# Last two experts of each token tile in a row, last norm in halves, one residual on GpSimd

## The chip, the cores and the metric

The kernel runs on all 8 cores of one Trainium2 chip, each core on one sequence of the batch with the same program. The metric is the device time in microseconds (us) of the slowest core. In the profile the span of a core is the time from its first to its last instruction.

## What is computed

A transformer block on x of shape (8, 1024, 256), float32. Attention with 16 heads of 16 comes first; then a mixture of experts, which the change touches:

```python
x = x + layernorm(attention(layernorm(x)))      # causal, 16 heads
n = layernorm(x)
scores = sigmoid(n @ gate_w.T)                  # 16 experts
inds = top_k(scores + expert_bias, 8)
combine = 2.826 * picked scores / their sum     # 0 for the 8 others
y = sum_e combine[:, e] * ((silu(n @ w_gate[e].T) * (n @ w_up[e].T)) @ w_down[e].T)
y = y + the same form with the shared weights, weight 1
x = x + layernorm(y)                            # layernorm: (v - mean) / sqrt(var + 1e-5)
```

Every core computes all 16 experts for all of its tokens and weights them by `combine`.

## The kernel before, in words

A core's 1024 tokens are two tiles (`NT` = 2) of 512, each of four subtiles (`SUB`) of 128 tokens. Each float32 product is three products of a high and a low part (`three_products`, L270 to L277). Two lists made ahead, `ATTENTION` (L133) and `EXPERTS` (L232), give the order of the steps, and each engine walks both lists and does its share of each step, in order, behind semaphore waits.

The experts are 34 passes, one for each of 17 weight sets `w` (0 is the shared one, `NW` = 17) and each tile `t`, in the order `ORDER` (L236): w 0 to 3 of tile 0, the same of tile 1, and then w = 4 to 16, each for tile 0 and then for tile 1. In words, of pass n:

- `products` (TensorE, L1233): gate and up products in two halves k, 24 matmuls of 512 columns, into banks 0 to 3.
- `hidden`: ScalarE's tanh of each half (L1039), VectorE's `gate` (L802: two operations for each half at L807 and L809), ScalarE's rounding (L1043), VectorE's low part (L813).
- `down` (TensorE, L1247): 24 matmuls of 256 columns into the pair of banks `ps_y(t)` (L431: banks 4 and 5 for tile 0, 6 and 7 for tile 1), two subtiles to a bank; it waits for hidden's low part (`s_hl`) and for VectorE to have summed what was in the banks (`s_acc`, `uses(n)`). VectorE's `accumulate` (L816) adds the product times `combine` to `y` (L829, four sums of 128x256).
- In the list, the products of pass n + 1 stand ahead of down n, so TensorE covers the hidden work of one pass with the products of the next. For the last pass nothing does.

GpSimd splits the weights of later experts into high and low parts (`split`, L662), in a ring of four sets behind the last pass that uses the old set.

A norm (class `Norm`, L280) is: `bn_stats` of each subtile on VectorE (L297), `join` (L300: four `bn_aggr` at L303), `root` on GpSimd (L306 to L314: variance plus epsilon, minus the mean, the power -1/2, shift = minus mean times that), and then `apply` on ScalarE (L316 to L320) or `apply_beside` on GpSimd (L322, L326). There are four: `n_x` before attention, `n_z` after it, `n_x1` before the experts, `n_y` behind them. ScalarE applies `n_x`, `n_z` and `n_y`, GpSimd `n_x1`. `n_z` and `n_x1` of tile 0 lie inside the attention, those of tile 1 among the first expert passes.

When the last set of a tile is summed (pass 32 for tile 0, 33 for tile 1), VectorE takes the moments of `y` (L832), GpSimd its root (L696). Behind the last down come the steps `finish` 0 and 1: ScalarE applies the norm into `xn` (L1047), VectorE adds it to `x` subtile by subtile (L930), and SP stores each half tile (L601 to L606), all counted by one semaphore `s_ob`:

```python
for half in range(2 * NT):
    t, subs = half // 2, slice(half % 2 * SUB // 2, (half % 2 + 1) * SUB // 2)
    sp.wait_ge(s_ob, SUB // 2 * (half + 1))
```

Of the kernel before, what the change touches and what calls it, by code (L numbers as in the profile page):

```python
# [7 lines left out]
ALU = mybir.AluOpType  # L8
# [9 lines left out]
P = 128  # L18
# [213 lines left out]
def experts_schedule():  # L232
# [3 lines left out]
    order = [(w, t) for t in range(NT) for w in range(WBUF)] + [(w, t) for w in range(WBUF, NW) for t in range(NT)]  # L236
# [10 lines left out]
    for n in range(4, len(order)):  # L247
        if n + 1 < len(order):
            steps += hidden(n + 1)
        steps.append(("down", n))  # L250
    steps += [("finish", t) for t in range(NT)]
# [28 lines left out]
class Norm:  # L280


    def __init__(self, sb, sem, name, exponent):
# [5 lines left out]
        self.exponent = exponent  # L289
        self.stats, self.aggr, self.power, self.shift, self.done = (  # L290
            sem(f"{name}_{k}") for k in ("stats", "aggr", "power", "shift", "done"))
# [8 lines left out]
    def join(self, dve, t):  # L300
        dve.wait_ge(self.stats, SUB * (t + 1))
        for s in range(SUB):
            last = dve.bn_aggr(self.mv[:, t, s], self.st[:, t, s])  # L303
        last.then_inc(self.aggr, 1)

    def root(self, pool, t):  # L306
        pool.wait_ge(self.aggr, t + 1)
        pool.tensor_scalar(self.sh[:, t], self.mv[:, t, :, 1], EPS, None, ALU.add).then_inc(self.power, 1)
        pool.tensor_scalar(self.ng[:, t], self.mv[:, t, :, 0], -1.0, None, ALU.mult).then_inc(self.power, 1)
        pool.wait_ge(self.power, 3 * t + 2)  # L310
        pool.tensor_tensor(self.rs[:, t], self.sh[:, t], self.exponent[:].broadcast_to((P, SUB)), ALU.pow
                           ).then_inc(self.power, 1)
        pool.wait_ge(self.power, 3 * t + 3)
        pool.tensor_tensor(self.sh[:, t], self.ng[:, t], self.rs[:, t], ALU.mult).then_inc(self.shift, 1)  # L314

    def apply(self, act, t, src, dst):  # L316
        act.wait_ge(self.shift, t + 1)
        for s in range(SUB):
            act.activation(dst(s), src(s), ACT.Identity, bias=self.sh[:, t, s:s + 1], scale=self.rs[:, t, s:s + 1]  # L319
# [10 lines left out]
def build(nc, x_in, w1_in, b1c_in, b1v_in, w2_in, gate_in, ebias_in, w_in, ident_in, masks_in,  # L330
# [4 lines left out]
    with ExitStack() as es:  # L335
# [95 lines left out]
        def ps_y(t):  # L431
            return ps[:, 4 + 2 * t:6 + 2 * t].rearrange("p a (b d) -> p (a b) d", d=D)
# [9 lines left out]
        norms = [Norm(sb, sem, n, exponent) for n in ("norm_x", "norm_z", "norm_x1", "norm_y")]  # L442
# [889 lines left out]
```

## Time and profile before

| what | value |
|---|---|
| time, median of 3 runs | 530.31 us (528.26 to 531.17) |
| profiled execution, its own time | 531.16 us |
| span of its slowest core, core 2 | 529.4 us |
| spans of the 8 cores | 524.2 to 529.4 us |
| mean granted TensorE clock of core 2 | 0.983 of full speed |
| TensorE matmul busy | 493.2 us, 93% of the span |
| VectorE busy | 354.3 us, 67% |
| ScalarE busy | 200.9 us, 38% |
| GpSimd busy | 190.3 us, 36% |
| chain that ended last, largest shares | TensorE 77%, VectorE 10%, DMA 4% |

The times are of one execution, of core 2. PE is TensorE (PEld its weight loads), DVE is VectorE, ACT is ScalarE, POOL is GpSimd, SPq is the queue on which SP issues transfers. The granted clock is the share of full speed that the throttle gave TensorE. A row of the timeline merges like instructions in a row: its time reaches from the first's start to the last's end, and instructions of an engine can overlap a little; in brackets stand the idle time of the engine before it and what ended it. The mean time is an average over stages with different limits; only the rows of a stage tell what limits it.

### The profile page before, as it was taken

What the parts mean: (1) busy time and instruction counts of PE and PEld (TensorE: products, weight loads), DVE (VectorE), ACT (ScalarE), POOL (GpSimd) and SP (SyncE); (2) the same over time, 40 slices, a digit from 0 to 9 for tenths busy, and PEclk for the clock granted to TensorE, in tenths of its full rate; (3) what the DMA queues carried; (4) which work ended last, traced back from release to release, by engine and by line L of the source; (5) the groups of instructions that cost most, each with busy time, mean ns of one, the idle gap of its engine ahead of it and who ended that gap; (6) DMA issues with size and microseconds to landing.
All of it is one profiled execution on the core that took longest, in us unless ns stands there. A gap on an engine that the chain in (4) does not pass through costs nothing.

```text
span 529.4 us, 7718 instructions; the slowest of 8 cores (524.2 to 529.4 us)
## 1 busy us (share of the span) xinstructions
PE 493.2 (93%) x2892; PEld 386.7 (73%) x2892; DVE 354.3 (67%) x715; ACT 200.9 (38%) x366; POOL 190.3 (36%) x227
## 2 busy tenths in 40 slices
PE   6899688998999799999999999999999999999991
PEld 3677565666657454688788888888888888888881
DVE  2569775579974965176768667566666757666666
ACT  4441237655462679433232322322232322323233
POOL 8794002333320442204009845423553245500002
PEclk9999789999999999999999999999999999999996
DMA  7369646002000012200001231011101210000002
GB/s 201 92 138 226 133 95 177 5 5 62 3 2 2 2 62 62 61 1 1 2 1 61 67 113 30 31 61 59 61 8 53 61 59 1 1 1 1 0 1 79
DMA packets 14956, 27.57 MB, mean 52 GB/s; under 512 B 5852, under 2 KB 8552, under 8 KB 14920
## 3 DMA queue, kind: packets, MB, share of 16 engines
q1 hardware_dynamic: 13560, 26.87, 18.7%
q0 software_dynamic: 1152, 0.20, 0.5%
q8 instruction: 23, 0.38, 0.3%
q14 instruction: 13, 0.11, 0.1%
q10 hardware_dynamic: 208, 0.02, 0.0%
HBM read 21.53 MB, written 5.24 MB: 51 GB/s over the span
## 4 chain that ended last, share of the span: by engine, by line
PE 77%; DVE 10%; DMA 4%; ACT 3%; issue 2%; POOL 2%; ACTq 1%; SPq 0%; POOLq 0%
PE banks L276 56%; PE banks L1118 11%; PE banks L1220 6%; DVE max L883 3%; PE banks L1122 2%; DMA w_stage<-in_w 2%; ACT probs L1015 1%; DMA sums<-attn_raw 1%; PE banks L1093 1%; DMA q_stack<-neg_max 1%; ACT normed L319 1%; DVE probs L829 1%; DVE norm_x_stats L774 1%; DVE norm_y_stats L297 0%; ACTq L510 0%
## 5 line engine op out<-in xcount | busy, mean ns | idle before, releaser
L276 PE MATMUL banks<-xT_hi,k_stack 128*128 128x512 f32 x544 | 176.7, 396 | 1.1 <-issue 0.8
L276 PEld LDWEIGHTS banks<-xT_hi,k_stack 128*128 128x128 f32 x544 | 102.3, 188 | 24.9 <-issue 1.7
L883 DVE TENSOR_REDUCE max<-banks 128x1 f32<-128x512 f32 (+3 forms) x160 | 93.7, 627 | 31.3 <-PE banks L1122 20.9
L1015 ACT ACTIVATE probs<-banks 128x512 f32<-128x512 f32 (+2 forms) x160 | 82.0, 559 | 78.1 <-PE banks L1122 62.0
L276 PE MATMUL banks<-xT_lo,k_stack 128*128 128x512 f32 x272 | 107.5, 395 | 0.0
L276 PEld LDWEIGHTS banks<-k_stack 128*128 128x128 f32 x816 | 101.9, 190 | 4.3 <-DVE k_stack L813 0.9
L276 PE MATMUL banks<-k_stack 128*128 128x256 f32 x816 | 103.2, 283 | 0.7 <-DVE k_stack L813 0.7
L1039 ACT ACTIVATE probs<-banks 128x512 f32<-128x512 f32 x68 | 40.5, 598 | 162.4 <-PE banks L276 162.3
L807 DVE SCALAR_TENSOR_TENSOR probs<-probs,banks 128x512 f32<-128x512 f32 x68 | 46.7, 687 | 81.8 <-ACT probs L1039 81.7
L668 POOL TENSOR_TENSOR k_stack<-w_stage,one 128x512 fp32r<-128x512 f32 x39 | 45.0, 1154 | 113.7 <-PE banks L276 113.7
L1118 PE MATMUL banks<-q_stack,k_stack 128*128 128x512 f32 (+2 forms) x192 | 65.1, 393 | 5.6 <-DMA q_stack<-neg_max 4.1
L1118 PE MATMUL banks<-k_stack,q_stack 128*128 128x512 f32 (+2 forms) x192 | 65.1, 390 | 2.7 <-ACT probs L1015 1.0
L276 PEld LDWEIGHTS banks<-xT_lo,k_stack 128*128 128x128 f32 x272 | 51.2, 188 | 10.7
L1118 PEld LDWEIGHTS banks<-q_stack,k_stack 128*128 128x128 f32 x192 | 34.3, 194 | 30.8 <-DVE max L883 13.7
L1043 ACT ACTIVATE k_stack<-probs 128x512 fp32r<-128x512 f32 x68 | 42.7, 628 | 35.7 <-DVE probs L809 35.7
L829 DVE SCALAR_TENSOR_TENSOR probs<-banks,combine,probs 128x256 f32<-128x256 f32 x128 | 53.0, 476 | 2.4 <-PE banks L276 2.4
L672 POOL TENSOR_TENSOR k_stack<-w_stage,k_stack 128x512 fp32r<-128x512 f32 x39 | 50.8, 1302 | 3.1
L813 DVE TENSOR_TENSOR k_stack<-probs,k_stack 128x512 fp32r<-128x512 f32 x68 | 49.0, 723 | 3.0
L809 DVE SCALAR_TENSOR_TENSOR probs<-probs,banks 128x512 f32<-128x512 f32 x68 | 46.7, 687 | 2.3
L1118 PEld LDWEIGHTS banks<-k_stack,q_stack 128*128 128x128 f32 x192 | 34.8, 196 | 17.9 <-DVE max L883 6.2
L1220 PE MATMUL banks<-probs,v 128*32 128x512 f32 (+3 forms) x384 | 41.0, 499 | 5.2 <-ACT probs L1015 4.0
L510 POOL DMA_DIRECT2D q_stack<-neg_max x28 | 14.8, 536 | 60.9 <-DVE neg_max L907 60.9
(120 smaller groups left out, 440.9 us busy)
## 6 DMA issues: line engine op xcount, KB each, us to landing
w_stage<-in_w SPq DMA_DIRECT2D x18, 768.0 KB, 4.6
qk_scratch<-qk_hi SPq DMA_DIRECT2D x8, 256.0 KB, 6.2
qk_scratch<-qk_lo SPq DMA_DIRECT2D x8, 256.0 KB, 6.6
q_stack<-qk_scratch SPq DMA_DIRECT2D x12, 128.0 KB, 3.0
k_stack<-qk_scratch SPq DMA_DIRECT2D x6, 256.0 KB, 5.7
out<-x SPq DMA_DIRECT2D x4, 256.0 KB, 2.2
w_stage<-in_place SPq DMA_DIRECT2D x1, 768.0 KB, 11.9
q_stack<-qk_scratch SPq DMA_DIRECT2D x12, 64.0 KB, 3.1
```

Of the source, the lines that this page charges most:

```text
L276: last = pe.matmul(out, a(c), b(c), start=(c == 0 and n == 0), stop=(c == chunks - 1 and n == 2))
L668: pool.tensor_tensor(wh[:, r, a].rearrange("p c n -> p (c n)"), es_[w % STAGES][:, a].rearrange("p c n -> p (c n)"), one[:].broadcast_to(( ...
L672: pool.tensor_tensor(wl[:, r, a], es_[w % STAGES][:, a], wh[:, r, a].bitcast(F32), ALU.subtract).then_inc(s_el, 1)
L807: dve.scalar_tensor_tensor(v[:, k], th[:, k], 1.0, ps_g[:, k], ALU.add, ALU.mult).then_inc(s_g, 1)
L809: dve.scalar_tensor_tensor(h[:, r, k], v[:, k], 0.5, ps_u[:, k], ALU.mult, ALU.mult).then_inc(s_h, 1)
L813: dve.tensor_tensor(hl[:, r, k], h[:, r, k], hh[:, r, k].bitcast(F32), ALU.subtract).then_inc(s_hl, 1)
L829: dve.scalar_tensor_tensor(y[:, t, s], ps_y(t)[:, s], combine[:, t, s, w - 1:w], y[:, t, s], ALU.mult, ALU.add).then_inc(s_acc, 1)
L883: dve.tensor_reduce(m[:, par[0]:par[-1] + 1, pr, i % SUB], heads(step, par, 0, seen(n, i, part)), AX.X, ALU.max).then_inc(s_mx, 1)
L1015: act.activation(pt[:, key % PROBS, 2 * pr + par[0]:2 * pr + par[-1] + 1, 0:w], heads(step, par, wide - w, wide), ACT.Exp, scale=float(DH) ...
L1043: act.activation(hh[:, n % 2, k], h[:, n % 2, k], ACT.Copy).then_inc(s_hh, 1)
L1118: last = pe.matmul(heads(step, pars, 0, wide)[:, i], lhs(par), rhs(par), start=i == 0, stop=mask_at is None and par == pars[-1])
L1220: last = pe.matmul(po[hd * SLOT:(hd + 1) * SLOT, TILE - w:TILE], vs[:, j, col:col + SLOT], pt[:, key % PROBS, hd, 0:w], start=j == 0, stop ...
```

## The change

The order of passes: up to w = 14 as before, and then w = 15 and 16 of tile 0 (passes 30 and 31), and w = 15 and 16 of tile 1 (32 and 33). The step `finish` 0 moves from behind the last down to the place between the hidden work of pass 33 and down 32. The pair of down banks follows the pass number from pass 8 on. The class `Norm` takes a number of pieces: `n_y` has two, so its joining, root and the wait in `apply` go by half tiles; for all norms the two small operations (epsilon, sign) move from `root` on GpSimd to `join` on VectorE, with a wait of VectorE for its own joining. VectorE takes the last moments half by half between the sums. The residual add of tile 0 moves from VectorE to GpSimd, and `s_ob` becomes one semaphore for each tile.

```diff
-    order = [(w, t) for t in range(NT) for w in range(WBUF)] + [(w, t) for w in range(WBUF, NW) for t in range(NT)]
+    order = [(w, t) for t in range(NT) for w in range(WBUF)] + [(w, t) for w in range(WBUF, NW - 2) for t in range(NT)]
+    order += [(w, t) for t in range(NT) for w in (NW - 2, NW - 1)]
...
         if n + 1 < len(order):
             steps += hidden(n + 1)
+        if n + 1 in finish:
+            steps.append(finish[n + 1])
         steps.append(("down", n))
-    steps += [("finish", t) for t in range(NT)]
+    steps.append(("finish", 1))
     follow = []
     for step in steps:
...
-    def __init__(self, sb, sem, name, exponent):
+    def __init__(self, sb, sem, name, exponent, pieces=1):
...
     def join(self, dve, t):
-        dve.wait_ge(self.stats, SUB * (t + 1))
-        for s in range(SUB):
+        for piece in range(self.pieces):
+            self.join_piece(dve, t, piece)
+
+    def join_piece(self, dve, t, piece):
+        each = SUB // self.pieces
+        dve.wait_ge(self.stats, SUB * t + each * (piece + 1))
+        for s in range(each * piece, each * (piece + 1)):
             last = dve.bn_aggr(self.mv[:, t, s], self.st[:, t, s])
         last.then_inc(self.aggr, 1)
+        dve.wait_ge(self.aggr, self.pieces * t + piece + 1)
+        subs = slice(each * piece, each * (piece + 1))
+        dve.tensor_scalar(self.sh[:, t, subs], self.mv[:, t, subs, 1], EPS, None, ALU.add).then_inc(self.ready, 1)
+        dve.tensor_scalar(self.ng[:, t, subs], self.mv[:, t, subs, 0], -1.0, None, ALU.mult).then_inc(self.ready, 1)
     def root(self, pool, t):
-        pool.wait_ge(self.aggr, t + 1)
-        pool.tensor_scalar(self.sh[:, t], self.mv[:, t, :, 1], EPS, None, ALU.add).then_inc(self.power, 1)
-        pool.tensor_scalar(self.ng[:, t], self.mv[:, t, :, 0], -1.0, None, ALU.mult).then_inc(self.power, 1)
-        pool.wait_ge(self.power, 3 * t + 2)
-        pool.tensor_tensor(self.rs[:, t], self.sh[:, t], self.exponent[:].broadcast_to((P, SUB)), ALU.pow
-                           ).then_inc(self.power, 1)
-        pool.wait_ge(self.power, 3 * t + 3)
-        pool.tensor_tensor(self.sh[:, t], self.ng[:, t], self.rs[:, t], ALU.mult).then_inc(self.shift, 1)
+        each = SUB // self.pieces
+        for piece in range(self.pieces):
+            count = self.pieces * t + piece
+            subs = slice(each * piece, each * (piece + 1))
+            pool.wait_ge(self.ready, 2 * count + 2)
+            pool.tensor_tensor(self.rs[:, t, subs], self.sh[:, t, subs], self.exponent[:].broadcast_to((P, each)),
+                               ALU.pow).then_inc(self.power, 1)
+            pool.wait_ge(self.power, count + 1)
+            pool.tensor_tensor(self.sh[:, t, subs], self.ng[:, t, subs], self.rs[:, t, subs], ALU.mult
+                               ).then_inc(self.shift, 1)
...
     def apply(self, act, t, src, dst):
-        act.wait_ge(self.shift, t + 1)
+        each = SUB // self.pieces
         for s in range(SUB):
+            if s % each == 0:
+                act.wait_ge(self.shift, self.pieces * t + s // each + 1)
             act.activation(dst(s), src(s), ACT.Identity, bias=self.sh[:, t, s:s + 1], scale=self.rs[:, t, s:s + 1]
                            ).then_inc(self.done, 1)
...
-        def ps_y(t):
-            return ps[:, 4 + 2 * t:6 + 2 * t].rearrange("p a (b d) -> p (a b) d", d=D)
+        def ps_y(n):
+            return ps[:, 4 + 2 * y_banks(n):6 + 2 * y_banks(n)].rearrange("p a (b d) -> p (a b) d", d=D)
...
-        norms = [Norm(sb, sem, n, exponent) for n in ("norm_x", "norm_z", "norm_x1", "norm_y")]
+        norms = [Norm(sb, sem, n, exponent, pieces=2 if n == "norm_y" else 1)
+                 for n in ("norm_x", "norm_z", "norm_x1", "norm_y")]
...
+        s_ob = [sem(f"out_done{t}") for t in range(NT)]
+
+
+        def y_banks(n):
+
+            return ORDER[n][1] if n < NT * WBUF else n % 2
+
+        def banks_before(n):
+
+            return [m for m in range(n) if y_banks(m) == y_banks(n)]
...
                 for half in range(2 * NT):
                     t, subs = half // 2, slice(half % 2 * SUB // 2, (half % 2 + 1) * SUB // 2)
-                    sp.wait_ge(s_ob, SUB // 2 * (half + 1))
+                    sp.wait_ge(s_ob[t], SUB // 2 * (half % 2 + 1))
                     sp.dma_start(out[half * TILE // 2:(half + 1) * TILE // 2, :].rearrange("(s p) d -> p s d", p=P),
                                  x[:, t, subs]).then_inc(s_out, 16)
...
                         if w == NW - 1:
                             n_y.root(pool, t)
+                    if step.kind == "finish" and step.args[0] == 0:
+                        for s in range(SUB):
+                            pool.wait_ge(n_y.done, s + 1)
+                            pool.tensor_tensor(x[:, 0, s], x[:, 0, s], xn[:, s], ALU.add).then_inc(s_ob[0], 1)
...
+                def last_moments(t, n, half):
+
+                    for s in range(half * SUB // 2, (half + 1) * SUB // 2):
+                        dve.wait_ge(s_acc, SUB * n + s + 1)
+                        dve.bn_stats(n_y.st[:, t, s], y[:, t, s]).then_inc(n_y.stats, 1)
+                    n_y.join_piece(dve, t, half)
+
                 def accumulate(n):
...
                     for s in range(SUB):
+                        if w == NW - 1 and s == SUB // 2:
+                            last_moments(t, n, 0)
                         dve.wait_ge(s_yp, SUB * n + with_bank(s))
                         if w == 0:
-                            dve.tensor_copy(y[:, t, s], ps_y(t)[:, s]).then_inc(s_acc, 1)
+                            dve.tensor_copy(y[:, t, s], ps_y(n)[:, s]).then_inc(s_acc, 1)
                         else:
-                            dve.scalar_tensor_tensor(y[:, t, s], ps_y(t)[:, s], combine[:, t, s, w - 1:w], y[:, t, s],
+                            dve.scalar_tensor_tensor(y[:, t, s], ps_y(n)[:, s], combine[:, t, s, w - 1:w], y[:, t, s],
                                                      ALU.mult, ALU.add).then_inc(s_acc, 1)
                     if w == NW - 1:
-                        n_y.moments(dve, t, lambda s: y[:, t, s], lambda s: dve.wait_ge(s_acc, SUB * n + s + 1))
+                        last_moments(t, n, 1)
...
-                    if step.kind == "finish":
+                    if step.kind == "finish" and step.args[0]:
                         t, = step.args
                         for s in range(SUB):
                             dve.wait_ge(n_y.done, SUB * t + s + 1)
-                            dve.tensor_tensor(x[:, t, s], x[:, t, s], xn[:, s], ALU.add).then_inc(s_ob, 1)
+                            dve.tensor_tensor(x[:, t, s], x[:, t, s], xn[:, s], ALU.add).then_inc(s_ob[t], 1)
...
                     if step.kind == "finish":
                         t, = step.args
-                        after(act, s_ob, SUB * t)
+                        if t:
+                            act.wait_ge(s_ob[0], SUB)
                         n_y.apply(act, t, lambda s: y[:, t, s], lambda s: xn[:, s])
...
                     pe.wait_ge(s_hl, KC * (n + 1))
-                    if uses(n):
-                        pe.wait_ge(s_acc, SUB * (uses(n)[-1] + 1))
+                    if banks_before(n):
+                        pe.wait_ge(s_acc, SUB * (banks_before(n)[-1] + 1))
                     elif t:
...
                         tok = slice(s * P, (s + 1) * P)
-                        three_products(pe, ps_y(t)[:, s], lambda c: hh[:, b, c, tok], lambda c: hl[:, b, c, tok],
+                        three_products(pe, ps_y(n)[:, s], lambda c: hh[:, b, c, tok], lambda c: hl[:, b, c, tok],
                                               lambda c: wh[:, r, 2, c], lambda c: wl[:, r, 2, c], KC).then_inc(s_yp, 1)
```

## Rows read from the trace of the kernel before

**Rows 1.** Busy time of one stretch, the expert passes: us, then PE, PEld, DVE, ACT, POOL, PEclk.

```profile
259.00:515.40 256.40, 255.75 (x1449) 222.05 (x1447) 172.14 (x319) 71.13 (x121) 94.71 (x78) 1.00 0.11 35
```

**Rows 2.** Timeline of core 2: start, us, engine, line, operation, tiles; in order.

```profile
506.90 1.65 DVE L829 SCALAR_TENSOR_TENSOR probs<-banks,combine,probs 128x256 f32<-128x256 f32 x4
...
509.84 0.69 DVE L807 SCALAR_TENSOR_TENSOR probs<-probs,banks 128x512 f32<-128x512 f32 x1 [1.29 <-ACT probs L1039]
...
512.64 0.69 DVE L807 SCALAR_TENSOR_TENSOR probs<-probs,banks 128x512 f32<-128x512 f32 x1 [1.39 <-ACT probs L1039]
...
513.97 1.47 DVE L813 TENSOR_TENSOR k_stack<-probs,k_stack 128x512 fp32r<-128x512 f32 x2
...
514.08 0.63 ACT L1043 ACTIVATE k_stack<-probs 128x512 fp32r<-128x512 f32 x1 [0.96 <-DVE probs L809]
...
515.36 1.65 DVE L829 SCALAR_TENSOR_TENSOR probs<-banks,combine,probs 128x256 f32<-128x256 f32 x4
...
515.49 3.14 PE L276 MATMUL banks<-k_stack 128*128 128x256 f32 x24 [0.66 <-DVE k_stack L813]
...
516.92 1.40 DVE L297 BATCH_NORM_STATS2 norm_y_stats<-probs 128x6 f32<-128x256 f32 x4
...
518.65 1.63 DVE L829 SCALAR_TENSOR_TENSOR probs<-banks,combine,probs 128x256 f32<-128x256 f32 x4
...
521.62 0.38 DVE L303 BATCH_NORM_AGGREGATE norm_y_meanvar<-norm_y_stats 128x2 f32<-128x6 f32 x4
...
521.92 1.43 DVE L930 TENSOR_TENSOR x<-x,normed 128x256 f32<-128x256 f32 x4
...
522.09 0.31 POOL L308 TENSOR_SCALAR norm_y_shift<-norm_y_meanvar 128x4 f32<-128x4 f32 x1 [1.30 <-DVE norm_y_meanvar L303]
...
522.48 0.25 POOL L309 TENSOR_SCALAR norm_y_neg_mean<-norm_y_meanvar 128x4 f32<-128x4 f32 x1
...
522.67 4.51 SPq L604 DMA_DIRECT2D out<-x  x4
...
522.82 1.07 POOL L311 TENSOR_TENSOR norm_y_rstd<-norm_y_shift,minus_half 128x4 f32<-128x4 f32 x1
...
523.96 0.20 POOL L314 TENSOR_TENSOR norm_y_shift<-norm_y_neg_mean,norm_y_rstd 128x4 f32<-128x4 f32 x1
...
524.26 2.07 ACT L319 ACTIVATE normed<-probs,norm_y_shift,norm_y_rstd 128x256 f32<-128x256 f32 x4 [1.36 <-POOL norm_y_shift L314]
...
524.89 1.90 DVE L930 TENSOR_TENSOR x<-x,normed 128x256 f32<-128x256 f32 x4 [1.54 <-ACT normed L319]
```

**Rows 3.** Timeline, a down product and the sums behind it.

```profile
260.23 3.10 PE L276 MATMUL banks<-k_stack 128*128 128x256 f32 x24
...
262.00 0.88 DVE L829 SCALAR_TENSOR_TENSOR probs<-banks,combine,probs 128x256 f32<-128x256 f32 x2 [1.92 <-PE banks L276]
```

**Rows 4.** Groups of instructions by form, on GpSimd and VectorE.

```profile
L672 POOL TENSOR_TENSOR k_stack<-w_stage,k_stack 128x512 fp32r<-128x512 f32 x39 | 50.8, 1302 | 3.1
...
L326 POOL TENSOR_SCALAR normed<-x,norm_x_rstd,norm_x_shift 128x256 f32<-128x256 f32 x8 | 5.7, 714 | 0.2
...
L856 DVE RECIPROCAL picked_inverse<-picked_sum 128x4 f32<-128x4 f32 x2 | 0.4, 178 | 0.1
```

**Rows 5.** The chain that ended last: start, us, what; tile 1's first norm.

```profile
16.03 0.32 POOL norm_x_shift L308
```

**Rows 6.** Timeline of TensorE in the attention.

```profile
183.16 0.51 PE L1118 MATMUL banks<-q_stack,k_stack 128*128 128x512 f32 x1 [0.80 <-DVE max L883]
```

**Rows 7.** Timeline of TensorE among the first expert passes.

```profile
248.01 0.47 PE L276 MATMUL banks<-xT_hi,k_stack 128*128 128x512 f32 x1 [0.23 <-DVE probs L809]
```

**Rows 8.** Timeline of VectorE, two places beside GpSimd's weight splits.

```profile
278.42 2.98 DVE L813 TENSOR_TENSOR k_stack<-probs,k_stack 128x512 fp32r<-128x512 f32 x2
...
439.21 1.66 DVE L829 SCALAR_TENSOR_TENSOR probs<-banks,combine,probs 128x256 f32<-128x256 f32 x4
```

**Rows 9.** Busy time of one stretch behind an idle one, columns as in group 1.

```profile
56.00:64.00 8.00, 6.46 (x21) 5.77 (x22) 4.90 (x9) 2.01 (x4) 0.00 (x0) 0.57 0.43 107
```

More of the change, by code:

```diff
@@ L232, in experts_schedule @@
 def experts_schedule():
-    order = [(w, t) for t in range(NT) for w in range(WBUF)] + [(w, t) for w in range(WBUF, NW) for t in range(NT)]
+    order = [(w, t) for t in range(NT) for w in range(WBUF)] + [(w, t) for w in range(WBUF, NW - 2) for t in range(NT)]
+    order += [(w, t) for t in range(NT) for w in (NW - 2, NW - 1)]
+    finish = {order.index((NW - 1, 0)) + 2: ("finish", 0)}
     project = [("project", 1, s) for s in range(SUB)]
@@ L288, in __init__ @@
         self.sh = sb(f"{name}_shift", [P, NT, SUB])
-        self.exponent = exponent
-        self.stats, self.aggr, self.power, self.shift, self.done = (
-            sem(f"{name}_{k}") for k in ("stats", "aggr", "power", "shift", "done"))
+        self.exponent, self.pieces = exponent, pieces
+        self.stats, self.aggr, self.ready, self.power, self.shift, self.done = (
+            sem(f"{name}_{k}") for k in ("stats", "aggr", "ready", "power", "shift", "done"))
     def moments(self, dve, t, src, ready=lambda s: None):
@@ L465, in build @@
             "hidden_products", "tanh", "gated", "hidden", "hidden_hi", "hidden_lo"))
-        s_yp, s_acc, s_ob, s_out = sem("y_products"), sem("accumulated"), sem("out_done"), sem("out_stored")
+        s_yp, s_acc, s_out = sem("y_products"), sem("accumulated"), sem("out_stored")
+        s_ob = [sem(f"out_done{t}") for t in range(NT)]
[3 more added lines that the diff above has]
+            return [m for m in range(n) if y_banks(m) == y_banks(n)]
         def uses(n):
```

## The prediction, made before the change was run

> **What bounds the kernel now.** I read the busy time by stage first. From 259 to 515.4 us, half of the span, TensorE is busy for 255.75 of 256.40 us at a granted clock of 1.00 [rows 1]: the expert passes are bound by TensorE, and the order of passes alone gains nothing there, since each pass keeps its 48 matmuls. What can move is the tail behind the last matmul, so next I read the last passes in order of time [rows 2]. The reader should see five things.
>
> - The last rounding of pass 33 ends at 515.44 (a pair of 1.47 us from 513.97), and the last down product starts at 515.49. It takes 3.14 us, to 518.63.
> - VectorE starts the four sums of pass 32 at 515.36, then does tile 0's moments from 516.92. Only at 518.65 does it start the sums of pass 33.
> - A down product gives up its banks in two halves: in the pass of [rows 3] TensorE started at 260.23 and the first two sums at 262.00, 1.77 us later. By that, the first half of the last product is there at 515.49 + 1.77 = 517.26, and VectorE comes 1.39 us late to it because tile 0's moments stand in between.
> - Then everything is in series: sums (from 518.65), statistics, their joining (0.38 us), four operations on GpSimd (0.31, 0.25, 1.07, 0.20 us with gaps, 522.09 to 524.16), four activations (2.07 us) with the adds on VectorE behind them, the last ending at 524.89 + 1.90 = 526.79.
> - The output stores end their issue at 522.67 + 4.51 = 527.18, and the span ends at 529.4, 2.6 us behind the last add. That last 2.6 stays.
>
> **The change, part by part.**
>
> *Tile 0's ending moves forward.* With passes 30 and 31 on tile 0, its moments follow the sums of pass 31, which start at 506.90 and before left VectorE idle for 1.29 us before 509.84 [rows 2]. New there: statistics about 1.4 (four at a pitch of 0.33, the last 0.41), joining 0.38 plus a second start, two pairs of small operations at 0.30 (below). From 506.90: two sums 0.88, two statistics 0.66, joining 0.26, small pair 0.30 less 0.08 overlap, and all again, makes about 510.9. The gate's first half (two operations, 0.69 each) then ends at 512.3, and its second half begins as before at 512.64, when ScalarE's tanh is there. So this costs nothing, with some 0.35 us to spare; if the cover fails, each 0.1 us beyond moves the last down product, and with it the end, by 0.1.
>
> *Tile 0's activations and residual.* ScalarE's finish of tile 0 is queued behind the roundings of pass 33, free at 514.08 + 0.63 = 514.71. Four activations end at 516.8. GpSimd then does four adds of 128x256. Bounds for one: 0.71 us (one tensor operand, same size) and 1.30 us (two operands, twice the size) [rows 4]; I take 0.72, half of 1.30 plus a fixed tenth. They run from 515.4 to 518.3. Queued behind them on GpSimd is the norm of tile 1, whose first half (0.9 us) is wanted at 519.4 and second at 521.5: the end waits only if GpSimd is free later than 520.6, that is, if an add takes over 1.3 us. ScalarE's tile 1 waits for the same four adds, and has the same room. SP's first two stores go out then, so the last one meets no queue, which I put at nothing.
>
> *The banks.* By the number of the pass, each pass from 8 on gets the pair that it had (even or odd). Had the pair gone on following the tile, down 31 would wait for the sums of pass 30 and down 33 for those of 32; so this avoids a loss and gains nothing.
>
> *Tile 1's ending.* The sums of pass 32 still end at 517.01. Then: first half 517.26 to 518.14 (0.88, as in [rows 3]); two statistics to 518.80 (0.74, starting 0.08 before the sums end); joining to 519.06 (0.03 wait, 0.23); small pair to 519.36. Second half: sums from 519.28 to 520.16, there since 518.63; statistics to 520.82; joining to 521.08; small pair to 521.38. GpSimd 0.08 later, at 521.46: power, 0.08, product 0.20, 0.07 to ScalarE; two activations 0.60 + 0.49; 0.03; add 0.43.
>
> No row shows the small operations on VectorE; a reciprocal of 128x4 takes 0.18 [rows 4], and with a wait of 0.04 and the second 0.08 behind the first (the pitch of the joining) a pair is 0.30. Its bounds are 0.2 and 0.45. Nor is there a power of 128x2. It cannot cost more than the 1.07 of 128x4, and 0.62 is what it costs if the part above the product of the same shape (1.07 - 0.20, halved, plus 0.20) goes with the elements. I take 0.62, since the two rows differ in the operation alone. That ends the last add at 523.98, against 526.79: **-2.8 us** (-2.4 at the upper price).
>
> *Epsilon and sign on VectorE, in all norms.* On a chain through GpSimd it replaces 0.73 us (522.09 to 522.82, two operations with their gaps [rows 2]) by 0.30: -0.43. Tile 1's first norm has the same pair from 16.03 [rows 5], and its activations stand in ScalarE's queue ahead of the rounding of the first queries and keys: I count **-0.4** (0 to -0.5). In tile 0's two norms inside the attention VectorE pays 0.30 twice where TensorE waits for it: at 183.16 it had idled 0.80 us for a maximum [rows 6]. The second joining is ahead of that maximum, the first one gets back what GpSimd saves: **+0.2** (-0.2 to +0.6). In tile 1's two norms 0.43 is saved and then 0.30 paid in front of a gate for which TensorE waits 0.23 us [rows 7]: **0** (-0.2 to +0.3).
>
> The sum is -2.8 - 0.4 + 0.2 = -3.0 us. The profiled execution took 531.16 us (span 529.4 and 1.76 around it), so it would be 528.1; the median of the three runs is 0.85 lower, 530.31, so my number is 527.3.
>
> **A rule against this change.** Both engines can meet at SBUF. At 278.42 two of VectorE's operations with two SBUF operands took 2.98 us together (1.47 in [rows 2]) beside GpSimd's weight split, while at 439.21 four sums with one operand in PSUM took their usual 1.65 us beside the same work [rows 8]. Tile 0's adds on GpSimd run beside sums and statistics, which are of the second kind, so I count nothing. In the old tail, though, four residual adds on VectorE (two SBUF operands) took 1.43 us, undisturbed, beside the small GpSimd operations, of which the first took 0.31 [rows 2].
> The Trainium skill's page "SBUF — State Buffer", section "Who interferes with whom", says that a VectorE instruction with two SBUF inputs and a GpSimd one that reads SBUF exclude each other for the whole instruction. By that rule tile 1's first two adds on VectorE (from 521.4) and the power of its second half (from 521.5) would not overlap.
>
> **The rivals.**
> 1. *The power meets the adds.* The halves put VectorE's adds of subtiles 0 and 1 exactly beside the power of the second half. For it: the 2.98 of [rows 8]; against it: the undisturbed 1.43 of [rows 2]. Price: the power waits for the two adds, about 0.7 us, or it costs its full 1.07: with both, the tail gives only -1.7 and the time is 528.4.
> 2. *The front gives nothing.* The saved 0.4 vanishes in a later wait for DMA or VectorE, and the attention loses its 0.3 to 0.6: 530.31 - 2.8 + 0.4 = 527.9, in reach of no measurable change.
> 3. *Tile 0's adds hold GpSimd.* Place: GpSimd's queue before tile 1's norm. It decides from 1.3 us an add, and every 0.1 us more costs 0.4. At 1.6 us the time is 528.5, at 2.0 us, half as much again as the 1.30 row, 530.1. No row speaks for it.
> 4. *Slower: TensorE's clock falls in the attention.* The extra 0.6 us of VectorE work lengthens the waits between 165 and 184 us. After an idle stretch before 57 us the granted clock was 0.57 over 56 to 64 us (nearer to the 1.2 than the 2.4 GHz level) [rows 9]. The price of one more such stretch is 8 x 0.43 = 3.4 us, and 0.3 for the longer wait: 530.31 - 3.0 + 3.7 = 531.0. It decides as soon as one wait there sets off a fall. Against it: that stretch now holds its 0.80 us wait without one.
> 5. *The end is not set by this chain.* If the stores or another core set it, nothing changes: 530.3. The rows of the tail leave little room.
>
> **How the numbers follow.** Forecast (527.3): 0.55. Rival 1: 0.17. Rival 2: 0.15. Rival 3: 0.04. Rival 4: 0.05. Rival 5: 0.04. About 0.5% (2.65 us) is what a measurement of this kernel can tell from no change. The edge of "faster" is thus 527.66, 0.4 above my number, and the runs of the kernel before alone lie 2.9 us apart; so the forecast lands faster about 7 times in 10, rivals 1 and 2 some 3 to 4 times in 10: 0.39 + 0.11 makes 0.50 and, with a little for gains above the sum, 0.51. Slower by over 0.5% needs rival 4 with more than one fall, or rival 3 beyond 2.7 us an add: 0.03. The rest is 0.46. The low end takes the best of every bound (-2.8 - 0.5 - 0.2 - 0.2 = -3.7) and 1.2 of run spread: 525.4. The high end holds rivals 1, 2 and the milder rival 3 (528.5) and 1.4 of the same spread: 529.9. Rivals 4 and 5 stay outside, with less than 0.1 together.
>
> **What would show it.** In the new profile: the last add of VectorE about 8.5 us behind the last down product's start (11.3 before); that product still 0.66 us behind TensorE's work before it, as a longer wait means that tile 0's moments spilled over; GpSimd's adds near 0.7 us each and over before 519; the power of 128x2 near 0.6; the first product of tile 1's queries and keys 0.4 us earlier. I am wrong if the tail from that start is over 9.5 us, or if the time before 480 us moves by more than 1 us either way.

## The result, and the profile after

The median is 527.22 us over 20 runs, against 530.01 us for the kernel before, also 20 runs. The ratio is 0.9957, with a 95% interval of 0.9944 to 0.9969, which is 1.6 to 3.0 us less. The profiled execution took 527.73 us. The prediction said 527.3. In some executions all four cores of a die run at a lower granted clock and take longer; the medians hold them, the ratios, the intervals and the means of spans leave them out.

The profile is of core 2, the slowest of eight, and its span is 525.9 us against 529.4. In it the end of the kernel comes first, as a timeline of core 2 (start, us, engine, line, operation, tiles; in brackets the idle time before, and what ended it). The rows answer to [rows 2].

```profile
506.10 0.87 DVE L869 SCALAR_TENSOR_TENSOR probs<-banks,combine,probs 128x256 f32<-128x256 f32 x2
506.89 0.74 DVE L851 BATCH_NORM_STATS2 norm_y_stats<-probs 128x6 f32<-128x256 f32 x2
...
510.09 0.68 DVE L838 SCALAR_TENSOR_TENSOR probs<-probs,banks 128x512 f32<-128x512 f32 x1
...
511.85 0.69 DVE L838 SCALAR_TENSOR_TENSOR probs<-probs,banks 128x512 f32<-128x512 f32 x1 [0.35 <-ACT probs L1079]
...
513.17 1.47 DVE L844 TENSOR_TENSOR k_stack<-probs,k_stack 128x512 fp32r<-128x512 f32 x2
...
514.49 2.85 POOL L727 TENSOR_TENSOR x<-x,normed 128x256 f32<-128x256 f32 x4 [3.25 <-ACT normed L336]
...
514.70 3.14 PE L280 MATMUL banks<-k_stack 128*128 128x256 f32 x24 [0.66 <-DVE k_stack L844]
...
516.51 0.88 DVE L869 SCALAR_TENSOR_TENSOR probs<-banks,combine,probs 128x256 f32<-128x256 f32 x2 [0.30 <-PE banks L280]
...
518.36 0.17 DVE L316 TENSOR_SCALAR norm_y_shift<-norm_y_meanvar 128x2 f32<-128x2 f32 x1
518.43 0.16 DVE L317 TENSOR_SCALAR norm_y_neg_mean<-norm_y_meanvar 128x2 f32<-128x2 f32 x1
518.50 0.87 DVE L869 SCALAR_TENSOR_TENSOR probs<-banks,combine,probs 128x256 f32<-128x256 f32 x2
...
518.68 0.71 POOL L325 TENSOR_TENSOR norm_y_rstd<-norm_y_shift,minus_half 128x2 f32<-128x2 f32 x1 [1.34 <-DVE norm_y_neg_mean L317]
...
519.75 1.09 ACT L336 ACTIVATE normed<-probs,norm_y_shift,norm_y_rstd 128x256 f32<-128x256 f32 x2 [3.86 <-POOL norm_y_shift L328]
...
520.43 0.16 DVE L317 TENSOR_SCALAR norm_y_neg_mean<-norm_y_meanvar 128x2 f32<-128x2 f32 x1
520.50 0.80 DVE L970 TENSOR_TENSOR x<-x,normed 128x256 f32<-128x256 f32 x2
...
520.67 0.80 POOL L325 TENSOR_TENSOR norm_y_rstd<-norm_y_shift,minus_half 128x2 f32<-128x2 f32 x1 [1.01 <-DVE norm_y_neg_mean L317]
521.55 0.20 POOL L328 TENSOR_TENSOR norm_y_shift<-norm_y_neg_mean,norm_y_rstd 128x2 f32<-128x2 f32 x1
521.78 1.09 ACT L336 ACTIVATE normed<-probs,norm_y_shift,norm_y_rstd 128x256 f32<-128x256 f32 x2 [0.94 <-POOL norm_y_shift L328]
...
522.41 0.92 DVE L970 TENSOR_TENSOR x<-x,normed 128x256 f32<-128x256 f32 x2 [1.11 <-ACT normed L336]
```

What to see: tile 0's moments start at 506.89, and the gate's second half still has 0.35 us to spare before 511.85. The last down product starts at 514.70 after the same 0.66 us wait as before. VectorE is now idle when the first half of that product lands (the 0.30 before 516.51), where it came 1.39 us late. GpSimd's four adds are over at 517.34. The last add ends at 523.33, 8.63 us behind the start of the product, against 11.3.

The front, in timelines of the same core. ScalarE's first activation of this norm began at 18.17 before, 0.51 later:

```profile
16.27 1.02 POOL L325 TENSOR_TENSOR norm_x_rstd<-norm_x_shift,minus_half 128x4 f32<-128x4 f32 x1 [2.48 <-DVE norm_x_neg_mean L317]
...
17.66 2.08 ACT L336 ACTIVATE normed<-x,norm_x_shift,norm_x_rstd 128x256 f32<-128x256 f32 x4 [2.04 <-POOL norm_x_shift L328]
```

For the comparisons I measured four stretches on each of the eight cores of a profile. The **tail** goes from the end of VectorE's last low part (`L844`) to the end of the last write to `x`. The **front** goes from the end of tile 1's first joining to ScalarE's first activation of that norm. The **late attention** goes from the first group of eight `128*32 128x384` products after 155 us to the start of the expert gate's first product (218.13 on core 2). The **expert passes** go from there to the start of the tail. What lies between the front and the late attention waits for transfers and differs by up to 7 us from core to core in one profile, so nothing can be read from it.

```
us                front   late attention        expert passes   tail
before            2.28    48.22                 296.62          11.35
after             1.82    48.57, one core 49.63 296.52           8.68
```

The values are those of most cores. The eight cores of a profile agree to 0.04 us, but for the front of the kernel before (2.22 to 2.30) and the late attention of the kernel after, where core 5 took 1.06 us more.

### The profile page after: what moved, and what is told of

Its sections match the earlier page's. It is cut to its first block, busy times and chain, and to the rows that moved or that the text cites. A ratio compares the mean times of both kernels' runs of the same rounds, so it can differ in the third digit from the quotient of the medians.

```text
span 525.9 us, 7726 instructions; the slowest of 8 cores (519.5 to 525.9 us)
## 1 busy us (share of the span) xinstructions
PE 491.0 (93%) x2892; PEld 384.9 (73%) x2892; DVE 355.5 (68%) x731; ACT 200.8 (38%) x366; POOL 190.2 (36%) x219
## 4 chain that ended last, share of the span: by engine, by line
PE 78%; DVE 10%; DMA 4%; ACT 3%; issue 2%; POOL 1%; ACTq 1%; SPq 0%; POOLq 0%; DVEq 0%
PE banks L280 58%; PE banks L1159 10%; PE banks L1261 5%; DVE max L923 3%; PE banks L1163 2%; DMA sums<-attn_raw 2%; ACT probs L1055 1%; PE banks L1134 1%; DMA q_stack<-neg_max 1%; ACT normed L336 1%; DMA x<-in_x 1%; DMA inverse_by_head<-inverse_parts 1%; ACTq L537 0%; DVE xT_lo L744 0%; DVE k_stack L819 0%
## 5 line engine op out<-in xcount | busy, mean ns | idle before, releaser
L1159 PE MATMUL banks<-k_stack,q_stack 128*128 128x512 f32 (+2 forms) x192 | 63.8, 383 | 4.4 <-DVE max L923 2.3
L844 DVE TENSOR_TENSOR k_stack<-probs,k_stack 128x512 fp32r<-128x512 f32 x68 | 49.0, 723 | 3.0
```

The source lines that it names most:

```text
L844: dve.tensor_tensor(hl[:, r, k], h[:, r, k], hh[:, r, k].bitcast(F32), ALU.subtract).then_inc(s_hl, 1)
L1159: last = pe.matmul(heads(step, pars, 0, wide)[:, i], lhs(par), rhs(par), start=i == 0, stop=mask_at is None and par == pars[-1])
```

## The experiments

Three groups of kernels were each run beside the kernel before (its medians: 530.07, 530.41 and 530.55 us). The tail of the expectations is the stretch above; the prediction counts it from the start of the last down product, 0.05 us later.

**The change again, and its parts in the end of the kernel.** The changed kernel ran once more; its expectation:

> The changed kernel itself, as the yardstick of this call. Both theories: from the end of the last low part on VectorE to the last residual add 8.68 us on every core (11.35 before), mean of the 8 core spans some 3 us below the kernel before.

It took 527.71 us, ratio 0.9959 (0.9941 to 0.9977). The tail was 8.69 us, the late attention 48.57, and on two cores 49.6.

**The pair on VectorE in the last norm alone.** A flag of each norm says which engine adds epsilon and turns the mean's sign:

```
+        if self.on_dve:
+            dve.wait_ge(self.aggr, self.pieces * t + piece + 1)
+            self.small(dve, t, slice(each * piece, each * (piece + 1)))
...
+            if not self.on_dve:
+                pool.wait_ge(self.aggr, count + 1)
+                self.small(pool, t, subs)
...
+        norms = [Norm(sb, sem, n, exponent, pieces=2 if n == "norm_y" else 1, on_dve=n == "norm_y")
```

> Epsilon and sign go back to GpSimd in the three other norms; the last norm keeps them on VectorE. Theory A (front gives 0.4 to 0.5, attention takes 0.2 to 0.6): tail 8.68 as in the changed kernel, first query and key product 0.4 to 0.5 us later than there, mean core span within 0.3 us of it either way. Rival 2 (the front gives nothing and the attention loses 0.3 to 0.6): span 0.3 to 0.6 us shorter than the changed kernel.

It took 528.05 us, ratio 0.9962 (0.9941 to 0.9983). The tail was 8.68 on every core, the front 2.28 (2.22 to 2.37) and the late attention 48.22, both as before. So the end alone carries most of the gain, and the front's gain comes from the pair.

**The pair on VectorE in tile 1's first norm too** (`on_dve=n in ("norm_x", "norm_y")`, but not in the norms inside tile 0's attention):

> The two small operations stay on VectorE in the first and the last norm, and go back to GpSimd in the two norms between. Theory A: the front's 0.4 to 0.5 us is there and nothing is paid in the attention, so the span is 0.2 to 0.6 us below that of the changed kernel and 0.4 to 0.5 below the one with the tail alone. Rival 2: the same span as the one with the tail alone.

It took 527.44 us, ratio 0.9945 (0.9922 to 0.9968). The front was 1.82, the late attention 48.22 to 48.26. The mean of its spans lies 0.25 and 0.56 us below the two measurements of the changed kernel, where 0.2 to 0.6 was expected.

**The small operations alone.** The kernel before, with the two operations in `join` and nothing else of the change:

```
+        dve.wait_ge(self.aggr, t + 1)
+        dve.tensor_scalar(self.sh[:, t], self.mv[:, t, :, 1], EPS, None, ALU.add).then_inc(self.ready, 1)
+        dve.tensor_scalar(self.ng[:, t], self.mv[:, t, :, 0], -1.0, None, ALU.mult).then_inc(self.ready, 1)
```

> The kernel before with epsilon and sign on VectorE in all norms, nothing else. Theory A: the tail falls from 11.35 by 0.43 to 10.92 us, the front gains 0.4 to 0.5, attention gives 0.2 to 0.6 back: 0.4 to 0.7 us faster than before in all. Rival 2: only the tail's 0.43, less the attention's loss: 0 to 0.2 us faster.

It took 530.75 us, ratio 1.0007 (0.9990 to 1.0024). I had expected 0.4 to 0.7 us less, of which the runs show nothing (0.5 us less to 1.3 more), and a tail of 10.92; it was 11.23. The timeline of its slowest core shows why:

```profile
518.84 0.38 DVE L303 BATCH_NORM_AGGREGATE norm_y_meanvar<-norm_y_stats 128x2 f32<-128x6 f32 x4
519.26 0.17 DVE L306 TENSOR_SCALAR norm_y_shift<-norm_y_meanvar 128x4 f32<-128x4 f32 x1
519.34 0.16 DVE L307 TENSOR_SCALAR norm_y_neg_mean<-norm_y_meanvar 128x4 f32<-128x4 f32 x1
519.41 1.65 DVE L829 SCALAR_TENSOR_TENSOR probs<-banks,combine,probs 128x256 f32<-128x256 f32 x4
```

Tile 0's pair stands in front of the sums of pass 33, on an engine that is late to them already. It costs there most of what it saves behind them. In the old order of passes this part of the change is worth 0.12 us in the tail, 0.46 in the front, and it loses in the attention.

**The order of passes, the banks and GpSimd's residual**, without the halves and with the pair on GpSimd (`pieces=1`, `on_dve=False`, and `n_y.moments` behind the four sums in place of `last_moments`):

> The new order of passes, the new bank rule and tile 0's residual on GpSimd; the last norm in one piece, epsilon and sign on GpSimd in every norm. My sum split up: tail 10.5 us (11.35 before, 8.68 with the whole change), since the sums of pass 33 start at 1.77 us behind the last down product instead of 3.16, but the second pair of them cannot start before 3.14. Nothing changes ahead of the tail. Rival 5 (the end is set elsewhere): the span does not follow the tail.

It took 529.98 us, ratio 0.9985 (0.9960 to 1.0010); the tail was 10.50, as expected.

**All but the halves** (`pieces=1`, and `n_y.moments` behind the four sums):

> The whole change but for the halves: all four sums, then all four statistics, one root, four activations. My sum: tail 10.1 us, 1.4 longer than with halves (one pair of activations 0.98, one pair of statistics and joining hidden, a power of 128x4 for one of 128x2). Rival 1 (the power meets the adds and halves give little): under 9.4 us.

It took 529.37 us, ratio 0.9978 (0.9958 to 0.9998), with a tail of 10.12. The 2.67 us of the tail are thus, added in this order: 0.85 for the order of passes with banks and residual, 0.38 for the pair, 1.44 for the halves.

**The banks go with the tile again:**

```
-            return ORDER[n][1] if n < NT * WBUF else n % 2
+            return ORDER[n][1]
```

> The whole change but for the banks, which follow the tile: down 31 then waits for the sums of pass 30, down 33 for those of 32. My reading: the sums of pass 30 are done 3 us before down 31 starts, so nothing there; down 33 starts 1.6 us later, behind the sums of pass 32, and the tail from the last low part is 10.3 us. Rival: the alternation is worth nothing, tail 8.7.

It took 529.49 us, ratio 0.9990 (0.9968 to 1.0011). The tail was 10.31 on four cores and 11.55 on the other four. On core 6, one of the latter, the timeline and the table by stretch (us, PE, PEld, DVE, ACT, POOL busy, PEclk, DMA share, GB/s) show the rest:

```profile
516.02 4.59 PE L280 MATMUL banks<-k_stack 128*128 128x256 f32 x24 [2.32 <-DVE probs L869]
```

```profile
516.00:520.60 4.60, 4.58 (x24) 4.40 (x24) 1.54 (x5) 0.00 (x0) 0.94 (x2) 0.63 0.33 114
```

The last product waits for the sums of pass 32 as I had read from the code: 2.32 us against 0.66. That is the 1.63 us of the four better cores. The wait is 2.32 us on all eight. On the four others the product ran at a granted clock of 0.63 to 0.65, nearer to 1.2 than to 2.4 GHz, and took 4.5 to 4.6 us instead of 3.1.

**Tile 0's residual on VectorE**, behind the sums of pass 32:

```
-                    if step.kind == "finish" and step.args[0] == 0:
-                        for s in range(SUB):
-                            pool.wait_ge(n_y.done, s + 1)
-                            pool.tensor_tensor(x[:, 0, s], x[:, 0, s], xn[:, s], ALU.add).then_inc(s_ob[0], 1)
...
+                    if step.kind == "down" and step.args[0] == len(ORDER) - 2:
+                        for s in range(SUB):
+                            dve.wait_ge(n_y.done, s + 1)
+                            dve.tensor_tensor(x[:, 0, s], x[:, 0, s], xn[:, s], ALU.add).then_inc(s_ob[0], 1)
```

> Tile 0's residual goes back to VectorE, between the sums of passes 32 and 33. My reading: four adds of 0.34 us pitch start at the end of the sums of pass 32 and push the first sums of pass 33 back by 1.1 us, tail 9.8 us. Rival: VectorE has the room while it waits for the product, tail at most 9.0.

It took 529.75 us, ratio 0.9980 (0.9952 to 1.0008); the tail was 9.64, 0.96 more than in the changed kernel. The four adds took 1.42 us on VectorE, 1.34 of it until the next sum began, and 0.38 of that time was free in the changed kernel (the 0.30 before 516.51, and 0.08 by which the next instruction begins before the sums end).

**GpSimd's adds twice, and three times.** In front of each add stand one or two more of the same size, into a spare part of the weights' buffer:

```
                             pool.wait_ge(n_y.done, s + 1)
+                            for i in range(1):
+                                pool.tensor_tensor(stage[:, i, s * D:(s + 1) * D], x[:, 0, s], xn[:, s], ALU.add)
```

> Each of tile 0's four residual adds on GpSimd is preceded by the same add into a spare tile: eight adds, 1.4 us of GpSimd for each subtile. Rival 3's rule with the durations of the changed kernel's profile (0.71 us an add, root of a half 0.98 us, GpSimd wanted free 1.0 us before the second half's root): free 0.5 us too late, tail 9.2 us (8.68 without). If GpSimd's room is larger than I read: 8.7.

> The same with two spare adds before each: twelve adds, 8.5 us of GpSimd. By rival 3's rule the root of the second half starts 3.3 us late: tail 12.0 us, and the kernel 0.5 to 0.7 us slower than before in spite of the rest. If the tail stays under 11.35, the slope of 0.4 us for each 0.1 us an add is wrong.

The first gave a tail of 9.64, and I read no more than its trace, as it ran twice only. The second had a tail of 11.88 and took 530.13 us, ratio 0.9999 (0.9982 to 1.0016), where I had expected 12.0 and 0.5 to 0.7 us more than before; an effect of that size the interval neither shows nor excludes. With adds twice, the timeline of VectorE and GpSimd shows what is late:

```profile
518.78 0.38 DVE L316 TENSOR_SCALAR norm_y_shift<-norm_y_meanvar 128x2 f32<-128x2 f32 x1
519.08 0.77 DVE L317 TENSOR_SCALAR norm_y_neg_mean<-norm_y_meanvar 128x2 f32<-128x2 f32 x1
519.09 0.72 POOL L728 TENSOR_TENSOR w_stage<-x,normed 128x256 f32<-128x256 f32 x1
519.75 0.86 DVE L871 SCALAR_TENSOR_TENSOR probs<-banks,combine,probs 128x256 f32<-128x256 f32 x2
519.77 0.72 POOL L729 TENSOR_TENSOR x<-x,normed 128x256 f32<-128x256 f32 x1
...
520.46 0.70 POOL L325 TENSOR_TENSOR norm_y_rstd<-norm_y_shift,minus_half 128x2 f32<-128x2 f32 x1
...
521.91 0.70 POOL L325 TENSOR_TENSOR norm_y_rstd<-norm_y_shift,minus_half 128x2 f32<-128x2 f32 x1 [0.47 <-DVE norm_y_neg_mean L317]
522.16 0.92 DVE L972 TENSOR_TENSOR x<-x,normed 128x256 f32<-128x256 f32 x2 [0.33 <-ACT normed L336]
522.68 0.45 POOL L328 TENSOR_TENSOR norm_y_shift<-norm_y_neg_mean,norm_y_rstd 128x2 f32<-128x2 f32 x1
```

GpSimd comes to the first power at 520.46, when tile 1's second half has not yet reached it. But VectorE's pair takes 0.38 and 0.77 us beside the adds instead of 0.17 and 0.16. From its start to the next sum it is 0.97 us instead of 0.14, and all of the second half moves by this 0.83. The last product on GpSimd, now beside residual adds, takes 0.45 instead of 0.20, and the power before it 0.70 instead of 0.80. Together these make 0.98, the tail's 0.97. They were in no estimate of mine.

**Three more pairs in the norms inside the attention**, into a spare tile, behind the pair that GpSimd waits for:

```
+        for i in range(3 if self.spare is not None else 0):
+            dve.wait_ge(self.ready, 2 * t + 2)
+            dve.tensor_scalar(self.spare[:, i, 0], self.mv[:, t, :, 1], EPS, None, ALU.add)
+            dve.tensor_scalar(self.spare[:, i, 1], self.mv[:, t, :, 0], -1.0, None, ALU.mult)
```

> The whole change, with the two small operations done four times (three times into a spare tile, behind the signal that GpSimd waits for) in the two norms between: 0.7 to 0.8 us more on VectorE at each of four places. For tile 1 the second place stands before a gate for which TensorE waits: 0.5 to 0.8 us. In the attention: if VectorE there is what TensorE waits for, as I priced it (+0.2 for one pair at each place), 0.5 to 1.5 us more, span 1.0 to 2.3 us above the changed kernel; if the attention hides it (rival), 0.5 to 0.8 above.

It took 529.31 us, ratio 0.9989 (0.9968 to 1.0009), 1.6 above the second median of the changed kernel. The late attention was 49.74, the expert passes 297.11: +1.17 and +0.59. Six operations at a pitch of 0.08 and three waits of 0.04 are 0.6 us in each norm. Tile 0's two norms show it in full, 1.17 of 1.2, and of tile 1's two norms one does. The attention hides none of VectorE's work at tile 0's norms. In front of tile 1's gate TensorE now waits three times as long as in [rows 7]:

```profile
248.75 0.47 PE L280 MATMUL banks<-xT_hi,k_stack 128*128 128x512 f32 x1 [0.70 <-DVE probs L844]
```

**A version with a shorter end still.** The placing of `front_and_tail`, and the last two subtiles finished by two engines. VectorE multiplies by the reciprocal root and adds `x` while GpSimd still works out the shift; then ScalarE adds the shift to one subtile and VectorE to the other:

```
+                        dve.wait_ge(n_y.power, 2 * t + 2)
+                        for s in range(SUB // 2, SUB):
+                            dve.scalar_tensor_tensor(x[:, t, s], y[:, t, s], n_y.rs[:, t, s:s + 1], x[:, t, s],
+                                                     ALU.mult, ALU.add).then_inc(s_scaled, 1)
...
+                        dve.tensor_scalar(x[:, t, SUB - 1], x[:, t, SUB - 1], n_y.sh[:, t, SUB - 1:], None, ALU.add
+                                          ).then_inc(s_ob[t], 1)
```

> Candidate: small operations on VectorE in the first and the last norm only, and tile 1's last two subtiles not through the normed tile: VectorE adds y times rstd to x as soon as the power is there, then ScalarE adds the shift of one subtile while VectorE adds that of the other. My sum: power + 0.08 to VectorE, two at a pitch of 0.36, then 0.3 and 0.6 side by side: tail 8.0 to 8.1 us (8.68), and the span 0.6 below the kernel with front and tail alone. If VectorE's two-operand adds hold up GpSimd's product or the power, as rival 1 has it: 8.4 or more.

It took 526.72 us, ratio 0.9943 (0.9924 to 0.9963), the lowest median of all; the interval overlaps those of `after_again` and `front_and_tail`, so the times alone do not show that it is faster than these. Its tail was 8.23 on all cores against 8.68, and the mean of its spans 522.00 us against 522.68 for `front_and_tail` (standard errors 0.23 and 0.17). The timeline of its slowest core:

```profile
519.02 0.80 POOL L331 TENSOR_TENSOR norm_y_rstd<-norm_y_shift,minus_half 128x2 f32<-128x2 f32 x1 [1.01 <-DVE norm_y_neg_mean L320]
...
519.86 0.91 DVE L980 SCALAR_TENSOR_TENSOR x<-probs,norm_y_rstd,x 128x256 f32<-128x256 f32 x2 [0.20 <-POOL norm_y_rstd L331]
...
520.46 0.51 ACT L1112 ACTIVATE x<-x,norm_y_shift 128x256 f32<-128x256 f32 x1 [1.27 <-DVE x L980]
...
520.87 0.35 DVE L984 TENSOR_SCALAR x<-x,norm_y_shift 128x256 f32<-128x256 f32 x1
```

VectorE takes up its work 0.04 us behind the power, where in the changed kernel the product on GpSimd and an activation stood between. I had expected a tail of 8.0 to 8.1, with two operations on VectorE at a pitch of 0.36; from start to end they take 0.91.

## Why the prediction came out as it did

**The tail: forecast -2.8, measured -2.67.** The order of the steps is the one that I had written down. The pair on VectorE takes 0.30 us with its wait, the 0.35 us to spare and the 0.66 us wait are as forecast, and an add of 128x256 on GpSimd takes 0.72. The term that was mis-sized is the power of 128x2. I took 0.62; alone it takes 0.70 to 0.71, and in the second half 0.80. That is +0.18 of the path, 0.10 of which came with rival 1's meeting. The other steps together came out 0.04 shorter than summed.

**Rival 1, the power meets the adds,** happened at a seventh of the 0.7 us that I gave for the wait. The adds ran from 520.50 to 521.30 and the power from 520.67 to 521.47, so they overlapped for 0.63 us, and the power took 0.09 to 0.10 more than alone. The Trainium skill's page "SBUF — State Buffer", section "Who interferes with whom", has the two exclude each other for the whole instruction. For the power the traces do not agree: beside the overlap of 0.63, in `adds_twice` an add began 0.25 us behind the power (522.16 and 521.91), and both took their usual time. For the short operations they agree. In `adds_twice` the product on GpSimd ended at 523.13, 0.05 us behind VectorE's two adds. The same section says that a tensor_scalar on VectorE can need the ports that it shares with GpSimd; the one of 0.77 us ended at 519.85, 0.04 behind the add of GpSimd beside it (519.09 + 0.72). So what a short operation loses here is the rest of the add that it meets, up to 0.6 us, and not a share of its own time.

**The front: forecast -0.4, measured -0.46** (2.28 to 1.82 on most cores). That it isn't lost again later can be seen only in the means. The mean of the eight spans, over the runs compared and with its standard error, is 525.86 ± 0.12 us for the kernel before, 523.53 ± 0.27 with the tail alone, and 522.68 ± 0.17 with the front as well. Rival 2 had the front give nothing; these speak against it, but the two last differ by 2.7 of their errors only.

**The attention: forecast +0.2, measured +0.35 on every core, and 1.0 more on some.** This is the step that failed, and rival 4's fall of the clock came with it. TensorE's waits in the timelines, first core 2 of the kernel before (the wait at 183.16 is in [rows 6]):

```profile
176.97 0.44 PE L1118 MATMUL banks<-k_stack,q_stack 128*128 128x384 f32 x1 [1.05 <-ACT probs L1015]
...
181.63 0.50 PE L1118 MATMUL banks<-q_stack,k_stack 128*128 128x512 f32 x1 [0.52 <-DVE max L883]
...
185.44 0.47 PE L1118 MATMUL banks<-q_stack,k_stack 128*128 128x512 f32 x1
```

Then core 2 of the changed kernel:

```profile
175.71 0.44 PE L1159 MATMUL banks<-k_stack,q_stack 128*128 128x384 f32 x1 [0.78 <-ACT probs L1055]
...
180.66 0.50 PE L1159 MATMUL banks<-q_stack,k_stack 128*128 128x512 f32 x1 [0.81 <-DVE max L923]
...
182.19 0.51 PE L1159 MATMUL banks<-q_stack,k_stack 128*128 128x512 f32 x1 [0.80 <-DVE max L923]
...
184.83 0.51 PE L1159 MATMUL banks<-q_stack,k_stack 128*128 128x512 f32 x1 [0.19 <-DVE max L923]
```

The wait for the first maximum grows from 0.52 to 0.81, which is the 0.30 of the pair in the second joining, as forecast. The wait for ScalarE gives back 0.27. So the two effects that I had priced cancel but for 0.02, where my term said +0.2. A third wait of 0.19 is new and was in no term: the product behind it starts 2.64 us after the one at 182.19, and before it was 2.28 us (183.16 to 185.44). This 0.36 is all that the late attention lost. Ahead of it, VectorE's cast and subtraction of a weight took 0.56 and 0.93 us instead of 0.42 and 0.69, beside GpSimd's four 128x256 operations of that norm, which now come sooner. That these are its cause is read from the trace and was not tried by itself.

And on core 5 of the same profile the clock falls behind these waits (timeline, then the table by stretch with its columns as in [rows 1], core 5's line; on core 4 the PEclk of that stretch was 1.00):

```profile
180.14 0.50 PE L1159 MATMUL banks<-q_stack,k_stack 128*128 128x512 f32 x1 [0.79 <-DVE max L923]
...
180.81 1.92 PE L1261 MATMUL banks<-probs,v 128*32 128x512 f32 x8
```

```profile
176.00:184.00 8.00, 6.40 (x28) 2.61 (x21) 7.86 (x22) 2.84 (x6) 4.99 (x10) 0.80 0.14 27
```

The eight products took 1.92 us instead of 1.06. The mean of 0.80 over the stretch has part of it at the 1.2 GHz level and the rest at 2.4, and the late attention of this core is 1.06 us longer than the others'. The same fall, with 1.0 us lost each time, is on 14 of the 64 cores of the eight profiles with the pair once in these two norms. With four pairs, where the two waits are 1.40 and 0.80 us, it is on 2 of 8, so the longer wait did not make it more frequent by much, if at all. Of the five kernels that leave the two norms as they were (before, `tail_only`, `front_and_tail`, `reorder_only`, `shared_end`, 40 cores) one core shows a fall. It came earlier there, behind the waits of 1.06 and 0.41 us for ScalarE, and the waits for VectorE that follow took it up: that core's late attention is 48.26. So rival 4's place and mechanism were right: the falls came with a wait grown from 0.52 to 0.81 and another of 0.80 behind it, though why they hit one core and not the next stays open. Its price was wrong: 1.0 us on about one core in five, where I had 3.4 on the core that ends last, from a stretch of 8 us at 0.57.

**Tile 1's norms: forecast 0, measured -0.10** (expert passes 296.62 to 296.52).

**The sum.** -2.67 - 0.46 + 0.35 + 1.0 x 14/64 - 0.10 makes -2.7; forecast was -3.0. The same sum of stretches, with the falls at their share of cores, against the change in the mean of the eight spans (errors 0.2 to 0.3):

```
                   from the stretches   from the spans
after              -2.7                 -2.9 and -2.6
tail_only          -2.7                 -2.3
front_and_tail     -3.1                 -3.2
small_ops_only     -0.1                 +0.1
reorder_only       -0.9                 -0.7
no_halves          -1.2                 -1.2
banks_by_tile      -0.4                 -0.7
residual_on_dve    -1.7                 -1.7
adds_three_times   +0.5                 +0.2
pairs_four_times   -0.9                 -0.7
shared_end         -3.6                 -3.7
```

The two columns differ by 0.4 us at most, and in both directions, so no effect much larger than that is left out. That the number came within 0.1 us of the median is luck in part: the steps missed by 0.3 in sum, and the interval is 1.4 wide. The kernel before, from whose three runs (530.31) I counted, has a median of 530.01 over 20, so the difference of the medians is 2.8 us and not 3.0.

**Rival 3** named the right place and a threshold, 1.3 us an add, but not the cost just beyond it: at two adds (1.4 us) the tail was 0.97 longer, not 0.4, because VectorE's pair was held as well. At three (2.1 us) it was 3.20 longer, which is what its 0.4 for each 0.1 us gives. **Rival 5** is refuted, as the tail's changes from +0.53 to -3.12 us all appear in the spans. **The banks** gain nothing, as forecast, and avoid a loss of 1.63 us, or 2.87 where the clock falls.

Left open: a root worked out on VectorE, which would take GpSimd out of the last chain, was not tried.

## What to carry to other kernels

Behind the last matmul, see which engine is late when the first half of the result lands, clear its queue, and then cut the ending into halves, which gave over half of the tail's gain here (1.44 of 2.67 us). A small operation moved onto another engine costs its pitch and its wait in full in each stage where that engine is the one waited for, so move it only where its own chain ends last. Before 0.3 us is added to a wait of TensorE, look at the waits beside it, as the clock may take a further microsecond on some cores.

## What the runs showed of the hardware

- After one wait of 2.32 us TensorE's next product ran at a granted clock of 0.63 to 0.65 on four cores of eight. After waits of 0.81 and 0.80 us a slow stretch followed on 14 of 64 cores, after 1.40 and 0.80 on 2 of 8, after 0.52 and 0.80 on none of 40. With the same program and the same waits, the clock stayed at 1.00 on the others.
- GpSimd's adds of 128x256 stretched VectorE's 128x2 tensor_scalar from 0.16 to 0.77 us, while the add itself kept its 0.72; the short operation ended 0.03 to 0.05 us behind the add. GpSimd's power of 128x2 lost 0.10 us where an add of VectorE was running as it began, and nothing where the add began 0.25 us behind it.
